# A sparse mixture-of-experts block: the token-sorting preparation rewritten with grid comparisons and shared between engines

**Trace summary.** How to read it: one execution, slowest core, us unless ns; L and a number is a source line. 1 busy time by engine, 2 the same in 40 slices (tenths; PEclk the granted TensorE clock), 3 DMA queues, 4 the chain that set the end, 5 groups by cost and what they waited for, 6 DMA issues and landing times.

```text
span 615.6 us, 11356 instructions
## 1 busy us (share of the span) xinstructions
PE 513.6 (83%) x3201; PEld 467.2 (76%) x3202; DVE 318.4 (52%) x746; ACT 166.1 (27%) x333; POOL 260.9 (42%) x400
## 2 busy tenths in 40 slices
PE   0767655799999999999999999999999991467674
PEld 0656543699999999999999999999999981264542
DVE  3898999633443344433444344433444332965744
ACT  1156655221122211221122121221122212304255
POOL 0323634524434444434444444434434327963430
PEclk9978888699999999999999999999999995679879
DMA  8409400523222222222222332232322136100003
GB/s 228 139 19 198 96 1 1 175 91 98 88 77 97 98 94 81 84 97 97 87 78 93 97 94 78 87 97 89 99 75 92 43 87 225 82 1 1 0 0 103
DMA packets 17358, 53.30 MB, mean 87 GB/s; under 512 B 3844, under 2 KB 8580, under 8 KB 17110
## 3 DMA queue, kind: packets, MB, share of 16 engines
q0 software_dynamic: 7952, 35.23, 18.0%
q1 hardware_dynamic: 8644, 17.70, 10.4%
q10 hardware_dynamic: 738, 0.05, 0.1%
HBM read 42.84 MB, written 10.13 MB: 86 GB/s over the span
## 4 chain that ended last, share of the span: by engine, by line
PE 71%; DVE 18%; DMA 4%; issue 3%; ACT 2%; POOL 1%; ACTq 0%; DVEq 0%; SPq 0%; POOLq 0%
PE ps L845 56%; PE ps L973 9%; PE ps L981 4%; DVE arena L1320 2%; DMA lnb_sb<-in_ln_b 2%; DVE hood L1241 1%; DVE arena L1222 1%; DVE tile_e L1337 1%; DMA tail<-mixed 1%; DVE stats L1195 1%; DVE arena L1327 1%; PE ps L907 1%; DVE tvar L1254 1%; DMA hood<-hoods,src_now 1%; PE ps L1162 1%
## 5 line engine op out<-in xcount | busy, mean ns | idle before, releaser
L845 PE MATMUL ps<-wt_parts,hood_parts 128*128 x852 | 166.4, 344 | 0.0
L845 PEld LDWEIGHTS ps<-wt_parts,hood_parts 128*128 128x128 f32 x852 | 145.7, 190 | 0.0
L1424 DVE TENSOR_TENSOR loop_sb<-ps,b_sb 128x96 f32<-128x96 f32 x71 | 18.3, 258 | 184.6 <-PE ps L845 184.6
L735 ACT ACTIVATE loop_sb<-ps 128x384 f32<-128x384 f32 x71 | 34.9, 491 | 249.9 <-PE ps L845 249.9
L557 POOL DMA_INDIRECT mixed<-loop_sb,dst_now x71 | 70.7, 996 | 58.2 <-POOL dst_now L554 54.9
L549 POOL DMA_INDIRECT hood<-hoods,src_now x71 | 70.8, 997 | 54.0 <-POOL src_now L546 54.0
L973 PE MATMUL ps<-k_sb,hood 128*128 128x128 f32 x497 | 67.7, 277 | 9.2 <-POOL hood L568 7.2
L845 PEld LDWEIGHTS ps<-w_sb,loop_sb 128*128 128x128 f32 x426 | 58.6, 191 | 20.0 <-issue 1.3
L845 PE MATMUL ps<-wt_high,hood_parts 128*128 x284 | 72.3, 336 | 0.0
L973 PEld LDWEIGHTS ps<-k_sb,hood 128*128 128x128 f32 x497 | 57.6, 147 | 10.7 <-issue 9.4
L546 POOL COPY src_now<-src_idx 128x1 uint32 (+1 forms) x71 | 15.0, 211 | 113.6 <-PE ps L973 106.8
(11 more groups left out here) (242 smaller groups left out, 676.9 us busy)
## 6 DMA issues: line engine op xcount, KB each, us to landing
hoods<-turn SPq DMA_DIRECT2D x4, 1164.0 KB, 17.1
tail<-mixed SPq DMA_DIRECT2D x8, 384.0 KB, 6.1
arena<-in_x SPq DMA_DIRECT2D x4, 384.0 KB, 6.5
w_sb<-in_w SPq DMA_DIRECT2D x1, 1152.0 KB, 16.1
hood<-in_x SPq DMA_DIRECT2D x1, 1152.0 KB, 6.9
out<-hood SPq DMA_DIRECT2D x6, 192.0 KB, 2.1
hood<-hoods,src_now POOLq DMA_INDIRECT x71, 3.9
mixed<-loop_sb,dst_now POOLq DMA_INDIRECT x71, 2.3
```

The source lines that it names most:

```text
L735: act.activation(hid[:, (s - 1) % 2, :], ps[:, 4 + (s - 1) % 2, 0:INNER], ACT.Gelu).then_inc(gelu_ready, 1)
L845: return pe.matmul(o, lhsT, rhs, start=first, stop=last, **more)
L1424: dve.tensor_tensor(res[:, (s - 2) % RING, :], ps[:, 7, 0:C], b2_sb[:, bass.ds(e, 1), :].rearrange("p a c -> p (a c)"), ALU.add).then_inc( ...
```

**Timings so far.**

- time, median of 3 (range): 618.61 us (615.9 to 619.23)
- profiled execution, time and span: 617.4 and 615.6 us
- PE, DVE, ACT, POOL busy: 513.6, 318.4, 166.1, 260.9 us
- DVE and PE busy in 20 to 110 us: 85.0 and 58.1 us
- first applying operation of the group norm: starts at 19.47 us
- square root of the token variance and Newton steps: 38.82 to 40.36 us
- token scaling on DVE (L1265), one operation: 3.36 us
- expert table on DVE, nine operations: 92.12 to 99.43 us
- index steps on DVE, nineteen operations: 99.65 to 104.79 us
- first matmul of the tile loop, first weights of tile 0 used: 111.20 and 115.14 us

**Computes.**

```python
logits = einsum('bchw,ec->behw', x, wg) + bg        # x: group-normed, 4 x 96 x 32 x 32
vals, idx = top_k(softmax(logits), 2)
tw = vals / vals.sum(-1)
# expert e: layer norm over channels, 96 -> 384, depthwise 3x3, gelu, 384 -> 96
out = sum_k tw[k] * expert[idx[k]](x)
x = x + out
x = x + spectral_block(group_norm(x))
```

**Change tried.**

- The one-hot rows are no longer made column by column. ACT writes a 16-bit grid of row numbers (in the room of `w2_sb`, whose load is moved behind the last use), and one comparison for each of the two choices makes 128x4096 entries. The layout of `hot_row` and `hot_num` is turned, so that PE reads both with a step of 32 elements. The pair number goes into `hot_num` and no longer into `hot_row`, and the division after the matmuls goes away. GpSimd no longer makes six of the rows.
- The expert table is one comparison, one reduction and one copy.
- In the first group norm DVE applies two of the four images and ACT the two others; the product `norm_w` is made while GpSimd takes the root.
- The root of the token variance is a power on GpSimd; the token scaling moves behind the column sums.
- The order of folds, one-hot rows and inversions is changed, and the source list is handed over ahead of the destination list.

```diff
--- before
+++ after
@@ -211,13 +211,14 @@
         k_sb = sb("k_sb", [128, (SORTING - SPECTRAL) * 128])
         ones = sb("ones", [128, 1], BF16)
         table_in = sb("table_in", [128, 1])
-        half = sb("half", [C, B])
+        half = sb("half", [128, B])
+        gshift = sb("gshift", [C, B])
         x0_all = arena[:, spare:spare + TOK]
         x0_sb = x0_all[0:C, :]
-        hot_row = x0_all.bitcast(BF16).rearrange("p (n r) -> p n r", r=128)
+        hot_row = x0_all.bitcast(BF16).rearrange("p (h r n) -> p h r n", r=128, n=W)
 
         hot_num = (arena[:, spare_whole:spare_whole + W * TILES].bitcast(BF16)
-                   .rearrange("p (n v t) -> p n v t", v=2, t=TILES))
+                   .rearrange("p (v t n) -> p v t n", v=2, n=W))
         sq_at = spare + TOK
         sq = part(arena, sq_at, [2 * GW * C])
         sort_at = sq_at + 2 * GW * C
...
@@ -265,6 +265,12 @@
         norm_w = part(turn, at_scratch + 2 * W * E + 128, [E, CO], CO)
         at_slots = at_scratch + 2 * W * E + 128 + E * CO
         pos, tile_no, row_no = (part(turn, at_slots + n * TOP * W, [TOP * W]) for n in range(3))
+        pair_half, tile_half, row_half = (part(turn, at_slots + 3 * TOP * W + n * W, [W]).bitcast(BF16) for n in range(3))
+        beyond = part(turn, at_scratch, [TILES, E - 1], 1)
+        expert_f = part(turn, at_scratch + TILES * (E - 1), [TILES], 1)
+
+        grid = (w2_sb[:, :, :, :].rearrange("p e j c -> p (e j c)")[:, 0:128 * W // 2].bitcast(BF16)
+                .rearrange("p (r n) -> p r n", n=W))
         hood_r = part(hood_parts, 0, [2, 2 * KS, 128])
         hood_t = part(loop_sb, 0, [2, KC - KS, 128])
         hid = part(loop_sb, at_hid, [2, INNER])
...
@@ -456,6 +463,8 @@
             sp.wait_ge(xt_ready, 1)
             for b in range(B):
                 sp.dma_start(columns_of[:, b, 1:H + 1, :].rearrange("w h k -> h w k"), windows(b * H, H)).then_inc(hoods_stored, 16)
+            sp.wait_ge(grid_read, 1)
+            sp.dma_start(w2_sb[:, :, :, :], w2).then_inc(ld["w2"], 16)
 
             sp.wait_ge(hood_turned, TILES)
             sp.dma_start(x_early, x[:, 0:X_EARLY]).then_inc(ld["x"], 16)
...
@@ -522,15 +531,10 @@
             for i in range(PAIRS):
                 for s in range(CHUNKS):
                     if by_pool(s):
+                        if i == 0 and s == CHUNKS - 1:
+                            pool.wait_ge(tvar_in, 1)
+                            pool.tensor_tensor(trstd[:, :], tvar[:, :], half[:, 0:1].to_broadcast([P, W]), ALU.pow).then_inc(trstd_out, 1)
                         fold_taps(i, s)
-                if i == 1:
-
-                    pool.wait_ge(row_ready, 1)
-                    for h in range(TOP):
-                        for n in range((h + 1) * W - HOT_POOL, (h + 1) * W):
-                            last = pool.tensor_scalar(hot_row[:, n, :], cst_half(SLOT_ROW), row_no[:, n:n + 1], n + 1.0,
-                                                      ALU.is_equal, ALU.mult)
-                        last.then_inc(hot_pooled, 1)
 
 
             for e in range(SPLIT_FIRST):
...
@@ -658,6 +663,19 @@
                     act.wait_ge(wef_pooled, i * J)
                 act.activation(nat_sb[:, :], ps[:, 3, 0:J * CO], ACT.Copy).then_inc(nat_copied, 1)
 
+            def spread_rows(h):
+                at = slice(h * 64, (h + 1) * 64)
+                act.activation(grid[:, at, :], cst(SLOT_ROW)[:, at].unsqueeze(2).to_broadcast([128, 64, W]),
+                               ACT.Copy).then_inc(grid_ready, 1)
+
+            spread_rows(0)
+            act.wait_ge(gshift_ready, 1)
+            for q in range(GL):
+                at = slice(q * W // GL, (q + 1) * W // GL)
+                for b in range(GN_DVE, B):
+                    v = columns(x0_sb)[:, at, b * H:(b + 1) * H]
+                    last = act.activation(v, v, ACT.Identity, scale=grstd[:, 0, b:b + 1], bias=gshift[:, b:b + 1])
+                last.then_inc(gn_act, 1)
             copy_natural(0)
 
 
@@ -669,8 +687,7 @@
                 act.activation(lg[:, g * GW:(g + 1) * GW, :], tok[:, :, C:C + E], ACT.Copy).then_inc(tok_copied, 1)
 
 
-            act.wait_ge(tvar_in, 1)
-            act.activation(tsd[:, :], tvar[:, :], ACT.Sqrt).then_inc(tsd_out, 1)
+            spread_rows(1)
 
 
             def copy_low(n):
@@ -884,6 +901,7 @@
             pe.wait_ge(ld["cg"], 16)
             for g in range(NG):
                 pe.wait_ge(gn_ready, g * GL // NG + 1)
+                pe.wait_ge(gn_act, g * GL // NG + 1)
                 if g >= 2:
                     pe.wait_ge(tok_copied, g - 1)
                 for i in range(GW):
@@ -914,19 +932,23 @@
                 mm(ps[:, 4 + 2 * (n % 2), :], minus_i[:, :], wt_r[:, e, 0:KA, j * 128:(j + 1) * 128],
                    False, True, skip_group_check=True).then_inc(low_ready, 1)
 
-            def two_experts(i, early=0, rest=True):
-
-                for s in range(early if rest else 0, CHUNKS if rest else early):
-                    if rest and early and s == early:
-                        for n in range(nth(i, 0)[0], nth(i, early)[0] - 1):
-                            low(n)
-                    fold(i, s, nth(i, s)[0] - 1 if s and rest else None)
+            def two_experts(i):
+                for s in range(CHUNKS):
+                    if i == 2 and s == HOT_BETWEEN:
+                        invert(1)
+                    fold(i, s, nth(i, s)[0] - 1 if s else None)
                     if s == 0:
                         natural(i, 4).then_inc(nat_dve, 1)
                     if s == 4 and i + 1 < PAIRS:
                         first_naturals(i + 1)
-                if rest:
-                    low((i + 1) * CHUNKS - 1)
+                low((i + 1) * CHUNKS - 1)
+
+            def invert(h):
+                pe.wait_ge(hot_ready, h + 1)
+                for n in range(W):
+                    last = mm(ps[:, 0, 0:2 * TILES], hot_row[:, h, :, n], hot_num[:, :, :, n].rearrange("p v t -> p (v t)"),
+                              h == 0 and n == 0, h == TOP - 1 and n == W - 1)
+                last.then_inc(slot_ready, 1)
 
             pe.wait_ge(tok_copied, NG)
             pe.wait_ge(cg_ready, 2)
@@ -948,20 +970,9 @@
                 last = mm(ps[:, 0, E:2 * E], colsum[:, h, :], same_expert[:, :], h == 0, h == 1)
             last.then_inc(rank_ready, 1)
             two_experts(1)
+            invert(0)
             two_experts(2)
-
-
-
-            for h in range(TOP):
-                pe.wait_ge(hot_ready, h + 1)
-                pe.wait_ge(hot_pooled, h + 1)
-                for n in range(W):
-                    last = mm(ps[:, 0, 0:2 * TILES], hot_row[:, h * W + n, :], hot_num[:, n, :, :].rearrange("p v t -> p (v t)"),
-                              h == 0 and n == 0, h == TOP - 1 and n == W - 1)
-                last.then_inc(slot_ready, 1)
-                if h == 0:
-                    two_experts(3, 2, False)
-            two_experts(3, 2)
+            two_experts(3)
 
 
             def turn_hood(t, s, i, free):
@@ -1198,15 +1209,6 @@
                 for b in range(B):
                     last = dve.bn_aggr(mv[:, n, b, :], stats[:, n, b, :])
                 last.then_inc(mean_in, 1)
-                if n == 0:
-
-                    dve.wait_ge(ld["const"], 2 * 16)
-                    dve.wait_ge(ld["gain"], 16)
-                    dve.wait_ge(ld["lnb"], 16)
-                    step(dve.tensor_tensor(norm_w[:, :, :], ident[0:CO, 0:CO].unsqueeze(1).to_broadcast([CO, E, CO]),
-                                       gain_sb[:, :].unsqueeze(2).to_broadcast([CO, E, CO]), ALU.mult))
-                    dve.tensor_copy(norm_w[0:C, :, C], lnb_sb[:, :]).then_inc(normw_ready, 1)
-
                 dve.wait_ge(mean_out, n + 1)
                 step(dve.tensor_copy(gmean[:, n, :], ps[0:C, 7, 0:B]))
                 dve.wait_ge(mean_in, n + 1)
@@ -1215,10 +1217,21 @@
                 dve.tensor_tensor(gdev[:, n, :], gvar[:, n, :], mv[:, n, :, 1], ALU.add).then_inc(var_in, 1)
                 dve.wait_ge(var_out, n + 1)
                 dve.tensor_scalar(gvar[:, n, :], ps[0:C, 7, B:2 * B], EPS, None, ALU.add).then_inc(rstd_in, 1)
+                if n == 0:
+
+                    dve.wait_ge(ld["const"], 2 * 16)
+                    dve.wait_ge(ld["gain"], 16)
+                    dve.wait_ge(ld["lnb"], 16)
+                    dve.tensor_copy(pair_half, cst(PAIR_NO)[:, 0:TOP * W])
+                    step(dve.tensor_tensor(norm_w[:, :, :], ident[0:CO, 0:CO].unsqueeze(1).to_broadcast([CO, E, CO]),
+                                       gain_sb[:, :].unsqueeze(2).to_broadcast([CO, E, CO]), ALU.mult))
+                    dve.tensor_copy(norm_w[0:C, :, C], lnb_sb[:, :]).then_inc(normw_ready, 1)
                 dve.wait_ge(rstd_out, n + 1)
+                if n == 0:
+                    dve.scalar_tensor_tensor(gshift[:, :], gmean[:, 0, :], -1.0, grstd[:, 0, :], ALU.mult, ALU.mult).then_inc(gshift_ready, 1)
```

(111 more changed lines are left out.)

**After the run.** Change in run time: +1.6%.

The changed kernel takes 628.12 us (627.65 to 628.68), against 618.49 us (615.9 to 619.23) before: 1.0164 times the time, 95% interval 1.0132 to 1.0195, so 9.6 us slower. The forecast was 603 us.

What follows compares the result with a forecast made beforehand. It took a long DVE chain beside the fold chain to bound the preparation: 25 us of DVE time saved, about 10 us kept back by the weights, minus 15 to 16 from 618.5, so 603 us, range 595 to 611.

Steps and rivals of the forecast that it cites:

- 25 us of DVE time: Preparation before the tile loop: group norm, token root, one-hot rows, expert table and index steps together save 25 us on DVE.
- its way to the slower side: Preparation: comparisons at old element rate, strided one-hot operands slow the inversions, folds end late; 623 us, chance of slower 0.04.
- The step that the loop is left alone: Tile loop: PE runs 71 tiles at its own pace, unchanged, so the gain is how much earlier the loop begins.
- The DVE terms of the one-hot rows and the expert table: Preparation on DVE: one-hot work 10 us in all, gain near 12; expert table from 7.3 to about 1.6, minus 5.5.
- the two terms up to there: First group norm: applying starts about 2.5 us earlier; eight of sixteen applying operations leave DVE for ACT, 4.3 us.
- 3 us had been charged: Token variance: the root on GpSimd covers 32 columns and may hold up the rank step, a cost of 3 us.
- Handing over the source list early: Index steps before the first gather: three operations fewer and the first gather freed early, minus 2 us.
- The 10 us held back for the fold chain: End of preparation: eight chunks follow the second inversion, so weights become the last wait and keep back about 10 us.
- the 1.67 us that the sum used: Fold chain through PE and ACT: each chunk needs 1.67 us, eight of them after the second inversion.

**Why the prediction was wrong.**

The prediction said 603 us, range 595 to 611, from 618.5; the kernel took 628.1 us. It held that DVE sets the length of the preparation, that 25 us of DVE time go away, that the fold chain (24 weight chunks through PE and ACT) keeps back 10 of them, and that the tile loop is left alone.

The forecast was 25 us too low. With the layout of one matmul operand and the addresses of the loop's buffers put right the kernel took 615.8 us, so that about 12 us are these two, and the other 13 are gains of the preparation that did not arrive.

**The main cause of the slower time is on PE.** The prediction had DVE as the engine that sets the length, and the chain of waits of the changed kernel runs through PE instead. The change turned the layout of the one-hot operands so that DVE could compare densely; in the 64 matmuls that turn them into lists (two inversions of 32) PE then read the moving operand with a step of 32 16-bit elements. The 32 matmuls of each inversion went from 2.21 us to 8.30 and 8.25 us. Before, PE ran them while it waited for DVE anyway; now they stood in the fold chain, on the path. With this operand alone dense again (and the addresses of before in both), they took 2.30 and 3.47 us and the kernel fell from 623.97 to 615.78 us, that is by 8.2 us (7.1 us at the first gather), although DVE's passes became dearer by it. The turned stationary operand costs little: with it dense and the moving one turned an inversion still took 7.85 us, and with it turned and the moving one dense 2.30 us at full granted clock. The clock was not the cause: with the moving operand turned both inversions took 7.85 us in one trace, at granted clocks of 0.56 and 0.72. This is the failed step that cost most on the slower side: the prediction named the strided operands in its way to the slower side, 623 us, and gave them no term in the sum.

The Trainium skill, on the page "SBUF — State Buffer", in the section "Door 1: The DMA port swizzle", says that SBUF has 16-byte lines and that an access pays when it leaves the line of the one before. A step of 64 bytes leaves it each time. The 8.3 us against 2.3 us of the moving operand agrees; the stationary operand shows hardly any such price, with 2.30 us turned against 2.21 us dense.

**The step that the loop is left alone was wrong by 3.8 us.** A tensor removed and one added moved the loop's buffers by 544 bytes, from a multiple of 64 to 32 beside one. The matmuls with the 32-bit split operands went from 343 and 336 ns to 346 and 339 ns, a tile from 5.50 to 5.56 us, 71 tiles. With 544 unused bytes put back the tile took 5.50 us and the kernel 623.97 instead of 628.12 us. Of the buffers that moved, the traces point at `hood_parts`, the stationary operand of these matmuls: the matmuls that read `loop_sb` and the moved `w2_sb` kept their 270 ns. Moving one buffer alone was not tried.

**The DVE terms of the one-hot rows and the expert table were right and bought little.** The comparisons and passes without the constant factor came to 10.0 us as forecast (4.6 + 2.7 + 2.7): 1.33 us for a pass over 2272 elements, where the kernel before needed 2.51 us with 32-bit inputs. By the Trainium skill, "VectorE: DVE Perf Modes", section "What auto-detection actually checks", two-source operations double their rate if all tensors are 16-bit at step 1; 1.33 against 2.51 us agrees. With 16-bit inputs of which one had a step of 0 a pass took 2.51 us again, which agrees too. The expert table took 1.5 us (0.67, 0.65 and 0.18). In all DVE was busy for 63.9 us between 20 and 110 us, where it had been for 85.0. But DVE then waited 20.3 us for PE between 55 and 98 us, where it had waited 2.1 us.

**The group norm gained less than its terms.** The applying was expected to start 2.5 us earlier, near 17.0 us, with a product hidden under the root on GpSimd. It started at 19.20 us, 0.3 us earlier: the root took 1.75 us beside the product and not 1.02, and one operation for the shift that ACT needs took another 0.77 us. DVE applied its eight pieces by 21.86 us and ACT the others by 23.36 us, where DVE had been done with all at 28.02. The token matmuls behind it did not follow: PE worked without a break from 18.36 to 32.79 us, where it had ended the same matmuls at 33.31. The last step of the token variance came 3.5 us earlier (35.03 against 38.55 us), where the two terms up to there were 2.5 and 4.3 us. The root of that variance on GpSimd took 5.46 us and held a fold back; DVE waited 1.9 us for the column sums, where 3 us had been charged.

**Handing over the source list early gave nothing.** The prediction counted 2 us for it and for three dropped index operations. The list was ready at 98.0 us, and the first gather was issued at 113.75 us: GpSimd works in order and had its last folds and three splits of weights ahead of it, the splits 6.00 us, and these folds themselves waited for ACT and for the second inversion on PE. The prediction took the list as what the gather waits for, because it was so in the trace before.

**The 10 us held back for the fold chain were too little even without the slow inversions.** With the moving operand dense and the old addresses the gain over the kernel before is 0.5% (ratio 0.9921 to 0.9982), 2.4 us by the medians and not 15. Of the 13 us that are missing, up to 6.7 are DVE's own: its one-hot work took 18.3 us there, against 11.6 in the changed kernel, and was again in the chain of waits up to the second inversion. The rest is in the group norm, as told above, and behind that inversion, where PE, ACT and GpSimd end the preparation one after another: second inversion until 84.43 us, three splits on ACT at 91.35 us, the last folds, three splits on GpSimd from 97.49 to 103.49 us, first gather at 104.83 us. In the changed kernel two of the DVE folds had also been put behind the rank steps; PE was busy only 4.0 of 10 us from 47 us on, and the chunks after that took 2.30 us each at a granted clock of 0.66, not the 1.67 us that the sum used. Setting these folds ahead of the rank steps, with the moving operand dense and the old addresses, brought the gather 2.3 us forward and the median 1.1 us down, within the noise. That the splits of GpSimd are the next thing to move is read from the chain and was not tried.

One part stays open: the tail behind the last GELU took 109.4 us in the one profile of before, and 110.9 to 112.0 us in those of the changed kernel and of all six variants. The two profiled executions differ by 11.3 us: 5.7 in the preparation, 3.8 in the loop and 1.8 in this tail. The medians differ by 9.6 us, so that part of it may be the execution. PE was busy for 59.7 us in the tail before and 62.0 us after, with the same 281 matmuls and granted clocks of 0.77 and 0.76; what lengthened it was not tried.

**What to carry to other kernels.**

A layout has two readers: before turning it for the engine that writes it, price the turned reading on the engine that consumes it, here the moving operand of the matmuls, and ask whether that engine is still idle once the first has become faster. Price the other layout too: dense for PE, the same operand cost DVE 6.7 us more. When the busiest engine of a stretch loses 20 us, follow the second chain by its own gates, in program order of each engine, since a result handed over early is worth nothing to an engine that has other work queued ahead. And after any edit of the tensors compare the time of one round of the main loop in both traces; here a shift of addresses cost 3.8 us.

**What was not expected of the hardware.**

- Matmuls of 128x142 16-bit elements, both operands at a step of 64 bytes: 8.3 us for 32; moving operand alone dense: 2.3 us at full granted clock; stationary operand alone dense: 7.85 us, at granted clocks of 0.56 and 0.72 alike.
- DVE reading a 16-bit tensor at a step of 64 bytes: 4.0 us for 2272 elements, where a dense one with the same second operand takes 2.51 us, and 7.2 us for 4096, where the comparison with both inputs dense took 2.28.
- 544 bytes of shift, from a multiple of 64 to 32 beside one: 2 to 3 ns in each of the 18 matmuls of a tile that read `hood_parts`.
- A power on GpSimd: 1.02 us for four columns (1.75 us beside a DVE product), 5.46 us for 32.
- Casts of 128x768 on DVE took 2.15 us each while GpSimd split weights beside them, and 0.56 us each before, when it did not.
